# Decay differences by two broadcast subtractions on GpSimd and one minimum on VectorE per pair; products from the first microsecond; the inverse's matrix with its sign turned; a new order of the steps

## The edit

GpSimd's eight capped subtractions a pair become two plain ones of 128x512 with a broadcast column, and VectorE caps all 128x1024 at zero in place (`cut`) ahead of the exponential; the first pair stays as it was. The masks carry a minus sign, so that the inverse's matrix, the attention part and the crossed products come out negated; additions, copies and the sign of the norm weight follow from it, and the first update of `u` reads the f16 matrix itself instead of a transposed copy that TensorE made. TensorE issues 13 products of zeros before its first work, and 8 more idle ones between and before the steps of the last normalization. The gate weights are loaded ahead of the key weights, with a semaphore apart for the second gate load. The table of places is new throughout; only the place of `cut` is shown.

```diff
--- before.py
+++ after.py
@@ -57,7 +57,9 @@
 WARM = 4
-WARM_NORMS = 32
+WARM_NORMS = 36
+WARM_FIRST = 13
+WARM_GAP = 4
 
...
@@ -69,78 +71,79 @@
 PLACES = {
...
+    ("cut", 0): (94, 95, 269, 387, 427, 519, 650, 907), ("warmh", 6): (102,),
...
@@ -154,12 +157,13 @@
     t, j = i[:, None], i[None, :]
-    c32 = np.zeros((P, 5, P), np.float32)
+    c32 = np.zeros((P, 6, P), np.float32)
     c32[:, 0] = t == j
-    c32[:, 1] = t < j
-    c32[:, 2] = t < j
-    c32[:, 3] = t <= j
-    c32[:, 4] = t > j
+    c32[:, 1] = -1.0 * (t < j)
+    c32[:, 2] = -1.0 * (t < j)
+    c32[:, 3] = -1.0 * (t <= j)
+    c32[:, 4] = t <= j
+    c32[:, 5] = t > j
     eye16 = np.broadcast_to(np.eye(P, dtype=np.float16)[:, None], (P, 5, P)).copy()
...
@@ -360,14 +364,15 @@
             sp.dma_start(cst[:, 0], c32[:, 0]).then_inc(s_ident, 16)
+            sp.dma_start(wba_sb[:], wba.rearrange("(k p) n -> p k n", p=P)).then_inc(s_gatew, 16)
+            sp.dma_start(dta_sb[:], dta.partition_broadcast(P)).then_inc(s_dta, 16)
             first_weights(COL["k"], COL["k"] + 1).then_inc(s_wt_k, 16)
-            sp.dma_start(wba_sb[:], wba.rearrange("(k p) n -> p k n", p=P)).then_inc(s_gatew, 16)
-            sp.dma_start(dta_sb[:], dta.partition_broadcast(P)).then_inc(s_gatew, 16)
             sp.dma_start(cw[:], convw).then_inc(s_cw, 16)
             first_weights(COL["q"], COL["q"] + 1).then_inc(s_wt_q, 16)
-            sp.dma_start(cst[:, 1:5], c32[:, 1:5]).then_inc(s_cst, 16)
+            sp.dma_start(cst[:, 4:6], c32[:, 4:6]).then_inc(s_cst, 16)
             first_weights(COL["v0"], COL["v1"] + 1).then_inc(s_wt_v, 16)
             sp.dma_start(eye[:], eye16[:, 0:2]).then_inc(s_eye, 16)
+            sp.dma_start(cst[:, 1:4], c32[:, 1:4]).then_inc(s_masks, 16)
             sp.dma_start(levm[:], lev).then_inc(s_lev, 16)
...
@@ -522,6 +527,10 @@
 
+            pe.wait_ge(s_x16, 1)
+            for _ in range(WARM_FIRST):
+                nc.tensor.matmul(Y_BANK[:, :], x16[:, 0], x16[:, 0:4].rearrange("p m i -> p (m i)"), start=True, stop=True)
+
             pe.wait_ge(s_ident, 16)
...
@@ -533,7 +542,7 @@
                     pe.wait_ge(s_xT, 1)
-                    pe.wait_ge(s_gatew, 32)
+                    pe.wait_ge(s_gatew, 16)
                     for t in range(NT):
...
@@ -634,8 +643,8 @@
                     for m in range(8):
-                        nc.tensor.matmul(X_BANK[:, m * 64:(m + 1) * 64], N[:, m], halves(eye[:], 0)[:, 0, :, 0], start=True, stop=True)
-                    nc.tensor.matmul(packed(WT_BANK, 0), eye[:, 0], halves(N, 0)[:, :, :, 1], start=True, stop=True).then_inc(s_wlm, 1)
+                        mm = nc.tensor.matmul(X_BANK[:, m * 64:(m + 1) * 64], N[:, m], halves(eye[:], 0)[:, 1, :, 0], start=True, stop=True)
+                    mm.then_inc(s_wlm, 1)
                     return
...
@@ -674,7 +683,7 @@
                 guess = y0[:].rearrange("p n d -> p (n d)")
-                nc.tensor.matmul(R_BANK[:, :], eye[:, 1], guess, start=(c == 0), stop=False, skip_group_check=True)
+                nc.tensor.matmul(R_BANK[:, :], eye[:, 0], guess, start=(c == 0), stop=False, skip_group_check=True)
                 for n in range(4):
...
@@ -765,6 +774,7 @@
 
+            idle_products(WT_BANK, WARM_GAP)
             pe.wait_ge(s_ea, EA_XT)
...
@@ -818,7 +828,7 @@
                 if k == 0:
-                    act.wait_ge(s_gatew, 32)
+                    act.wait_ge(s_dta, 16)
                     nc.scalar.activation(alog_sb, alog_sb, ACT.Exp).then_inc(s_ga, 1)
...
@@ -914,8 +924,11 @@
                 if p == 0:
                     act.wait_ge(s_first_cap, 2)
-                need(act, s_cap, p - 1, 2, 2)
                 a = ex[:, p % 2].rearrange("p s v c i -> p (s v c i)")
+                if p == 0:
+                    nc.scalar.activation(a, a, ACT.Exp).then_inc(s_exp, 1)
+                    return
+                act.wait_ge(s_rc, p)
                 nc.scalar.activation(a, a, ACT.Exp).then_inc(s_exp, 1)
 
...
@@ -934,7 +947,7 @@
                 need(act, s_qx, p - 2, 2, 2)
-                nc.scalar.copy(cross[:, p % 2, s].rearrange("p a i -> p (a i)"), KQ_BANK[:, P:3 * P]).then_inc(s_cross, 1)
+                nc.scalar.mul(cross[:, p % 2, s].rearrange("p a i -> p (a i)"), KQ_BANK[:, P:3 * P], -1.0).then_inc(s_cross, 1)
 
...
@@ -947,13 +960,13 @@
                     if p == 0:
-                        act.wait_ge(s_bias, 4)
+                        act.wait_ge(s_x16, 1)
                 else:
                     need(act, s_wtm, p, 6, n - 1)
                 if n < 6:
-                    ins = nc.scalar.mul(halves(x16[:], n)[:, :, :, 0], packed(X_BANK, n), -1.0)
-                else:
-                    ins = nc.scalar.mul(x16[:, :, 0:64], X_BANK[:, :].rearrange("p (m c) -> p m c", c=64), -1.0)
+                    ins = nc.scalar.copy(halves(x16[:], n)[:, :, :, 0], packed(X_BANK, n))
+                else:
+                    ins = nc.scalar.copy(x16[:, :, 0:64], X_BANK[:, :].rearrange("p (m c) -> p m c", c=64))
                 ins.then_inc(s_xev, 1)
...
@@ -1028,6 +1041,7 @@
 
+            nc.vector.memset(x16[:], 0.0).then_inc(s_x16, 1)
             dve.wait_ge(s_x, 16)
...
@@ -1104,10 +1118,17 @@
                 ins.then_inc(s_first_cap, 1)
 
+            def cut(p, _):
+                if p == 0:
+                    return
+                need(dve, s_cap, p - 1, 2, 2)
+                a = ex[:, p % 2].rearrange("p s v c i -> p (s v c i)")
+                nc.vector.tensor_scalar(a, a, 0.0, None, ALU.min).then_inc(s_rc, 1)
+
             def mask(p, s):
                 need(dve, s_kk, p, 2, s + 1)
                 if p == 0:
-                    dve.wait_ge(s_cst, 16)
+                    dve.wait_ge(s_masks, 16)
                 need(dve, s_at, p - 2, 1, 1)
                 need(dve, s_nt, p - 2, 2, 2)
...
@@ -1137,8 +1158,12 @@
                 Ut = u16[:, p % 2]
                 if n == 0:
-                    need(dve, s_wlm, p, 6, 1)
+                    need(dve, s_n16, p, 2, 2)
                     dve.wait_ge(s_first_u, p + 1) if p < 2 else dve.wait_ge(s_ut[p % 2], 32 * (p // 2))
+                    if p == 0:
+                        dve.wait_ge(s_lev, 16)
+                    nc.vector.copy_predicated(halves(Ut, 0)[:, :, :, 1], by4(1, 0), halves(n16[:, p % 2], 0)[:, :, :, 1]).then_inc(s_uup, 1)
+                    return
                 else:
                     need(dve, s_wtm, p, 6, n)
...
@@ -1155,20 +1180,20 @@
                 nc.vector.tensor_tensor(rr[:].rearrange("p n d -> p (n d)"), vtok[:, p % 2, c].rearrange("p s v d -> p (s v d)"),
-                                        R_BANK[:, :], ALU.subtract).then_inc(s_r, 1)
+                                        R_BANK[:, :], ALU.add).then_inc(s_r, 1)
 
             def right_side(p, _):
                 need(dve, s_p, p, 1, 1)
                 need(dve, s_vt, p, 2, 2)
                 need(dve, s_y, p - 1, 4, 4)
                 nc.vector.tensor_tensor(r1h[:].rearrange("p n d -> p (n d)"), vtok[:, p % 2, 1].rearrange("p s v d -> p (s v d)"),
-                                        R_BANK[:, :], ALU.subtract).then_inc(s_r1h, 1)
+                                        R_BANK[:, :], ALU.add).then_inc(s_r1h, 1)
 
             def gated_outputs(p, _):
                 need(dve, s_hsq, p, 1, 1)
                 need(dve, s_z, p, 1, 1)
                 if p == 0:
-                    dve.wait_ge(s_nw, 16)
+                    dve.wait_ge(s_nwn, 1)
                 need(dve, s_op, p - 2, 1, 1)
...
@@ -1306,10 +1331,13 @@
                 nc.gpsimd.memset(bias[:, n:n + 1], value).then_inc(s_bias, 1)
-            nc.gpsimd.memset(x16[:], 0.0).then_inc(s_bias, 1)
             nc.gpsimd.memset(ones, 1.0).then_inc(s_bias, 1)
 
             def first_identities(p, which):
+                if p == 2 and which == 0:
+
+                    pool.wait_ge(s_nw, 16)
+                    nc.gpsimd.tensor_scalar(nw_sb[:], nw_sb[:], -1.0, None, ALU.mult).then_inc(s_nwn, 1)
                 if p >= 2:
...
@@ -1353,12 +1381,10 @@
                     if p == 1:
                         pool.wait_ge(s_gcol, 1)
-                for n in range(4):
-                    v, c = n // 2, n % 2
-                    h = 4 * p + 2 * s + v
-                    ins = nc.gpsimd.tensor_scalar(ex[:, p % 2, s, v, c], grow[:, p % 2, s, v, c], za[:, c, h:h + 1], 0.0,
-                                                  ALU.subtract, ALU.min)
-                ins.then_inc(s_cap, 1)
+                h = 4 * p + 2 * s
+                row = grow[:, p % 2, s]
+                col = za[:, :, h:h + 2].rearrange("p c v -> p v c").unsqueeze(3).to_broadcast([P, 2, 2, P])
+                nc.gpsimd.tensor_tensor(ex[:, p % 2, s], row, col, ALU.subtract).then_inc(s_cap, 1)
 
             def norm(p, s):
...
```

More of the change, by code:

```diff
@@ L71 @@
 PLACES = {
[L72 to L75, removed]
[3 rows of a table removed]
```

(42 more changed lines are left out.)

## The computation

```python
g = jnp.cumsum(g.reshape(Bq, H, NC, CHUNK), axis=-1)
decay = jnp.where(tril, jnp.exp(g[..., :, None] - g[..., None, :]), 0.0)
M = jnp.where(stril, jnp.einsum('bhncd,bhnmd->bhncm', k_beta, k) * decay, 0.0)
T = jax.scipy.linalg.solve_triangular(eye + M, jnp.broadcast_to(eye, M.shape), lower=True)
v_c = jnp.einsum('bhnij,bhnjd->bhnid', T, v_beta)
k_cumdecay = jnp.einsum('bhnij,bhnjd->bhnid', T, k_beta * jnp.exp(g)[..., None])
def step(state, inp):
    ...
    attn = jnp.einsum('bhcd,bhed->bhce', q_i, k_i) * dec_i
    v_new = v_i - jnp.einsum('bhcd,bhde->bhce', kcd_i, state)
    out_i = jnp.einsum('bhcd,bhde->bhce', q_i * jnp.exp(g_i)[..., None], state) + jnp.einsum('bhce,bhed->bhcd', attn, v_new)
...
x = x + _layernorm(attention(_layernorm(x)))
x = x + _layernorm(mixture(_layernorm(x)))
```

## Baseline

| what | value |
|---|---|
| time, median of 3 runs | 311.23 us (311.18 to 312.21) |
| the profiled execution: time, span of its slowest core (core 6) | 312.3 us, 310.5 us |
| spans of the eight cores | 307.0 to 310.5 us |
| mean granted TensorE clock: core 6, core 7 (span 307.0 us) | 0.988, 0.993 |
| TensorE, VectorE, ScalarE, GpSimd busy, whole span | 89%, 67%, 62%, 48% |

### Its profile

How to read it: one execution, slowest core, us unless ns; L and a number is a source line. 1 busy time by engine, 2 the same in 40 slices (tenths; PEclk the granted TensorE clock), 3 DMA queues, 4 the chain that set the end, 5 groups by cost and what they waited for, 6 DMA issues and landing times. The chain is left out here.

```text
span 310.5 us, 7234 instructions; the slowest of 8 cores (307.0 to 310.5 us)
## 1 busy us (share of the span) xinstructions
PE 277.2 (89%) x2709; PEld 232.4 (75%) x2709; DVE 207.6 (67%) x460; ACT 192.2 (62%) x350; POOL 149.7 (48%) x172
## 2 busy tenths in 40 slices
PE   1798769889999999999999989999898789999994
PEld 0677557767887887878878778797686467999882
DVE  2277971599987799789878787897754223434702
ACT  2268787764887887969986996788543461322000
POOL 1235983267079927986864785556390410000000
PEclk9999987999999999999999999999999999999999
DMA  4957011675104661527192090703007980061000
GB/s 120 316 173 211 4 69 50 256 227 184 34 13 150 250 170 36 204 103 184 41 341 83 17 348 13 253 2 99 7 2 223 332 310 2 2 263 43 2 0 17
DMA packets 12298, 40.01 MB, mean 129 GB/s; under 512 B 2404, under 2 KB 7016, under 8 KB 10728
## 3 DMA queue, kind: packets, MB, share of 16 engines
q1 hardware_dynamic: 12264, 39.55, 38.7%
HBM read 39.36 MB, written 0.18 MB: 127 GB/s over the span
## 5 line engine op out<-in xcount | busy, mean ns | idle before, releaser
L568 PE MATMUL fill<-xT,wt 128*128 128x256 f32 (+2 forms) x384 | 78.4, 348 | 2.0 <-DVE sil L1091 1.4
L568 PEld LDWEIGHTS fill<-xT,wt 128*128 128x128 f32 x384 | 60.9, 200 | 9.1 <-DVE sil L1091 2.4
L1091 DVE SCALAR_TENSOR_TENSOR sil<-fill,cw,sil 128x255 f32<-128x255 f32 (+1 forms) x144 | 58.7, 472 | 5.1 <-ACT sil L847 5.1
L1135 DVE CAST_PREDICATED t<-levm,x_bank 128x512 f16<-128x512 uint8 x48 | 34.0, 708 | 23.4 <-PE x_bank L644 22.0
L1359 POOL TENSOR_SCALAR ex<-grow,za 128x128 f32<-128x128 f32 x56 | 39.5, 720 | 0.7 <-DVE nt L1121 0.7
L1146 DVE CAST_PREDICATED u<-levm,wt_bank 128x512 f16<-128x512 uint8 x48 | 33.7, 703 | 2.1 <-PE wt_bank L651 1.3
L954 ACT ACTIVATE x<-x_bank 128x512 f16<-128x512 f32 x40 | 23.8, 594 | 17.2 <-PE x_bank L621 16.8
L847 ACT ACTIVATE sil<-fill,cw 128x256 f32<-128x256 f32 x48 | 20.4, 472 | 9.8 <-PE fill L568 9.7
L1402 POOL TENSOR_TENSOR hsq<-hsq,qsq 128x512 f32<-128x512 f32 x8 | 10.2, 1274 | 31.2 <-ACT hsq L976 31.2
L621 PEld LDWEIGHTS x_bank<-t,n 128*128 128x128 f16 x384 | 16.8, 98 | 10.1 <-DVE t L1135 6.8
L621 PE MATMUL x_bank<-t,n 128*128 128x64 f16 x384 | 19.5, 194 | 3.1 <-DVE t L1135 2.8
(11 more groups left out here) (199 smaller groups left out, 635.0 us busy)
## 6 DMA issues: line engine op xcount, KB each, us to landing
wt<-wqkvz SPq DMA_DIRECT2D x7, 1536.0 KB, 9.0
w1s<-w SPq DMA_DIRECT2D x7, 768.0 KB, 10.4
wo<-wout SPq DMA_DIRECT2D x8, 512.0 KB, 6.7
grow<-rowsc SPq DMA_DIRECT2D x7, 512.0 KB, 5.0
wt<-w SPq DMA_DIRECT2D x1, 3072.0 KB, 14.8
t<-eye SPq DMA_DIRECT2D x12, 128.0 KB, 2.5
u<-eye SPq DMA_DIRECT2D x12, 128.0 KB, 2.7
sil<-w SPq DMA_DIRECT2D x1, 1536.0 KB, 19.3
```

The costliest lines, as they stand in the source:

```text
L568: mm = nc.tensor.matmul(dst[:, at_col:at_col + TOK - first], w[:, c, s, kt], xT[:, kt, first:TOK], start=(kt == 0), stop=(kt == KT - 1))
L1091: nc.vector.scalar_tensor_tensor(out=dst, in0=src, scalar=c, in1=dst, op0=ALU.mult, op1=ALU.add).then_inc(s_tap, 1)
L1135: nc.vector.copy_predicated(halves(t16[:, p % 2], n)[:, :, :, 0], by4(2 * n, n), packed(X_BANK, n)).then_inc(s_tup, 1)
```

## Measured

New time over old: 1.0157, so slower.

The changed kernel takes 316.6 us (median of 4 runs, 316.45 to 316.69), against 311.2 us before: the ratio is 1.0157, with a 95% interval of 1.0129 to 1.0184. It is slower by about 1.6%, where 305.0 us was forecast. A few executions ran in a slower state, with a lower granted clock on one die; times and ratios leave them out.

A forecast was written before the change was run, and what follows sets the result against it. TensorE was taken to bound the loop over pairs, with other limits at the start and from 31 to 47 us. Sum: 311.2 - 3 - 2.5 - 1.7 + 1.4 + 0.3 = 305.7 us, lowered to 305.0 us, range 301.0 to 309.3 us.

The forecast's parts named there:

- The start gives 3 us: Start of the kernel: products from the first microsecond and earlier gate loads speed fills and gates, 3 us saved.
- In the loop TensorE sets the pace: Loop over pairs: TensorE is busy 33.06 of 34 us, and ScalarE's and VectorE's waits end on its banks.
- VectorE has slack: Loop, 99 to 133 us: VectorE is busy 28.46 of 34 us, so it can take on the minimum.
- the minimum costs 0.2 us a pair: Loop: VectorE's added 128x1024 minimum, estimated at 1.2 us in seven pairs, is charged 0.2 us a pair, 1.4 us.
- the product saved gives 1.7 us: Loop: TensorE loses one 387 ns product a pair, about 0.2 us at pipelined rate, 1.7 us over eight.
- the stretch that the prediction quotes: Loop, 99 to 133 us: the one window from which TensorE's pace and VectorE's slack were read.
- 31 to 47 us: 2.5 us from GpSimd's shorter work and the avoided clock drop: Stretch where GpSimd is nearly always busy: shorter subtractions and no drop to clock 0.57 save 2.5 us for both.
- The four idle products at the end cost 0.3 us: Tail: four idle products of 0.11 us ahead of the last normalization's transposes add 0.3 us.
- The strongest way to the other side: Minimum delays the inverse's updates by 1.2 us in seven pairs, late weights eat the front's gain: 313.5 us; slower 0.08.
- A chance of 0.08 for slower: Whole kernel: probability given to a slower result, beside 0.84 for faster by over 0.5% and 0.08 for within 0.5%.

## Afterwards

### Why the prediction was wrong

**The main cause: the new order of steps, which the prediction didn't read.** It costed the operations and treated the new table of places as neutral. Four times lead from the forecast to the result. The forecast was 305.0 us. With the products of zeros, the earlier gate weights, the turned signs and the idle products alone the kernel took 308.3 us. With all changed operations, but the order of before, it took 312.0 us, the time of before (ratio 1.0002). With the new order it took 316.6 us. So 3.3 us of forecast gains didn't come, the changed work on VectorE and GpSimd cost 3.7 us, and the order cost 4.6 us (by the ratios to the kernel before, timed beside each, 2.8 and 4.8 us for the last two).

About two thirds of the order's loss lie in the first 17 steps: with them alone in their old order the kernel took 313.3 us. There the new order puts the first half of the key fill ahead of the gates' product, the query fill ahead of the second half of the key fill, and gate steps between the three key taps. The key weights land later than the gate weights, so TensorE waited up to 3.76 us; on core 0, after a wait of 3.15 us, the granted clock was 0.50 from 12 to 16 us, that is 1.2 GHz, and the running sum of the decays, from which the first pair's decays follow, began at 17.4 us. On the eight cores it began at 14.0 to 18.0 us, before the change at 14.0 to 16.3 us, and with all changed operations in the old order at 11.1 to 12.6 us. Moving the gates' product alone to the front took 315.0 us, so, if the parts add, the fills and taps hold about as much as the gates. The Trainium skill, page "TensorE: Matmul & The Clock Gate", section "HAM oscillation — how this bites in real kernels", describes a kernel whose products wait for a DMA and start again at the half clock each time. The trace agrees on core 0 and differs on others: four fill products took 2.07 us after a wait of 3.15 us and 1.13 us after one of 1.31 us, but in a kernel with the same first steps three cores took 1.13 us after waits of 2.34 to 3.04 us. What besides the wait decides the drop is not shown.

**"The start gives 3 us": right in size for what was costed, lost in the change as it stands.** With the old order, and VectorE's and GpSimd's work as before, the kernel took 308.3 us (ratio 0.9913): the products of zeros and the earlier gate weights are worth about 3 us. On the slowest core, twelve fill products took 4.61 us before (eight of 256 and four of 132 columns, which the prediction took for one shape); they took 2.44 us on core 0 when all changed operations stood in the old order, and the gates 1.10 us instead of 1.94 us. In the changed kernel the first pair's inverse ended 1.1 us earlier than before on the best core (62.9 against 64.0 us) and 0.8 us later on the worst (67.9 against 67.1 us), and the worst sets the time.

**"In the loop TensorE sets the pace; VectorE has slack; the minimum costs 0.2 us a pair, the product saved gives 1.7 us": the minimum's path was wrong.** The loop, here from the end of the first pair's inverse to that of the last, grew by 4 us, from 169.2 to 173.2 us. With GpSimd's two plain subtractions and the minimum alone, in the old order, it took 171.8 us, 2.6 us more: 0.6 to 0.8 us in each of the first four steps from pair to pair, about nothing in the last three. In the first step VectorE had next to no slack: it was busy 26.97 of 28.0 us before the change; the stretch that the prediction quotes, 28.46 of 34 us, was one of several. In the next three it had 3.4 to 4.4 us of slack, and this did not help, as the minimum stands between GpSimd's subtraction and ScalarE's exponential. On core 3 the exponential never waited for VectorE before; with the minimum it waited four times, 4.7 us in all, and in two of these steps TensorE then waited 0.8 us for what ScalarE evicts next. The minimum was shorter than forecast, 0.93 us on average in that run and 0.78 us on the slowest core of the changed kernel, and not 1.2 us; its price was mis-sized by the share that the path pays, not by its length.

The product that TensorE lost bought nothing visible: with all changed operations in the old order the loop was 172.3 us, 0.5 us more than with the minimum alone. The prediction gave no price to the first update of `u`, now 982 ns instead of about 700. With the new order and the subtractions back on GpSimd, putting this update back as well took the loop from 174.7 us or more to 173.2 to 173.6 us, and the kernel from 319.3 to 316.6 us. In the changed kernel the sixth step from pair to pair took 24.1 us on core 3, with its first update of `u` at 1.73 us; with the order of before it took 22.9 us, with the update at 0.72 us.

**The two costs don't add.** With the new order and VectorE's and GpSimd's work as before the loop was again 173.2 to 173.6 us: the new order by itself makes the old operations' loop 4 us longer. These are not the same 4 us. There the fifth step from pair to pair took 27.4 us, against 25.7 us before the change and 25.6 us in the changed kernel; the first took 28.6 us, against 27.9 and 29.3 us. For the changed operations the order is worth 0.9 us of the loop (172.3 against 173.2 us on core 3), most of it in the sixth step. Which places in the order do this was not tried.

**"31 to 47 us: 2.5 us from GpSimd's shorter work and the avoided clock drop": not there.** GpSimd's work did shrink, from 39.5 to 15.7 us, but on a core without a drop in either kernel the way from the first inverse's first product to its last cast took 30.4 us before (33.6 to 64.0) and 30.3 us after (33.1 to 63.5). The drop's price was misread too: the prediction set the core with the drop, 310.5 us, against others at 307.0 us, but four of the eight cores drop there before the change, and one of them (core 7, 0.64 from 44 to 48 us) itself spans 307.0 us. Nor did GpSimd's shorter work avoid the drop: with all changed operations in the old order every core shows 0.57 to 0.80 from 40 to 44 us, and core 0 of the changed kernel 0.62 from 48 to 52 us.

**"The four idle products at the end cost 0.3 us": no.** From the last pair's cast to the end it is 73.7 us before and after; the idle products end 0.57 us before the normalized input comes, and in the new order there are 36 in that stretch instead of 40.

**The strongest way to the other side** (late weights eat the start's gain, the minimum costs its full length, 313.5 us) named both mechanisms, but not that the late weights would stand ahead of the gates and lower the clock. A chance of 0.08 for slower was far too small for a change that moves every step.

### What to carry to other kernels

When a change rewrites the order of an in-order schedule, read its first steps against the order in which the loads land: a step at the head of a queue that waits for a late load holds up all behind it. What products issued early win in clock can be lost again in the next wait: five of eight cores here ran the products behind it at a lower clock. The slack of an engine is to be read from each stretch between two marks, not from one window; and where a new operation stands between two other engines' steps, as the minimum here, it delays them even on an engine with slack. A single mark per repetition, here one cast a pair, tells on all cores at once where the time went.

### What the runs showed of the hardware

VectorE's minimum of 128x1024 f32 in place takes 0.68 us when undisturbed, as long as an addition of 128x512 that reads a bank (680 ns). Beside an operation of GpSimd it took up to 1.28 us, three times of seven on core 3 of the kernel with the minimum alone.

An update of `u` from the f16 matrix takes 0.72 us when GpSimd is idle, and up to 1.50 us beside it on core 0 of the changed kernel (1.73 us on core 3). Two of them on core 0, with the operations of both engines around them:

```profile
201.61 1.27 POOL L1428 TENSOR_TENSOR hsq<-hsq,qsq 128x512 f32<-128x512 f32 x1 [9.12 <-ACT hsq L989]
201.96 1.50 DVE L1165 COPY_PREDICATED u<-levm,n 128x512 f16<-128x512 uint8 x1
202.83 1.62 POOL L1371 TENSOR_TENSOR nl<-nt,n 128x512 f16<-128x512 f32 x1
...
225.56 0.72 DVE L1165 COPY_PREDICATED u<-levm,n 128x512 f16<-128x512 uint8 x1
226.73 0.75 DVE L1198 SCALAR_TENSOR_TENSOR hz<-products,nw_sb,zs 128x512 f32<-128x512 f32 x1 [0.45 <-ACT hsq L989]
226.84 1.28 POOL L1428 TENSOR_TENSOR hsq<-hsq,qsq 128x512 f32<-128x512 f32 x1 [5.49 <-ACT hsq L989]
```

The first begins 0.35 us into GpSimd's addition and takes 0.78 us longer than the second; the addition ends 0.92 us after the update's start. The form that read a bank stayed within 676 to 736 ns in all 48 before the change. The Trainium skill, page "SBUF — State Buffer", section "SBUF: two separate sides", says that VectorE with two SBUF inputs and GpSimd hold a shared pair of ports exclusively, the one that starts first blocking the other for a whole instruction. The trace agrees in kind: 1.50 us against 0.72 us.

Before the change the granted clock in the records reads 1.00 from 10 to 16 us on core 6, though twelve fill products took 4.61 us there, and 2.44 us for the same twelve at the same 1.00 where products of zeros ran before them and the order was that of before. Ahead of the first drop that the records hold, the durations of the products say more than that column.
